# Attention and feed-forward layer: gate, up, query and output products on 16-bit pairs instead of 32-bit pairs

### Which function is being tuned?

```python
xn = layernorm(x)                       # x: 2 x 1024 x 512, f32
q = (xn @ Wq.T)                         # 32 heads of 128, then rotated
k_r = rope(xn @ Wkr.T); c = xn @ Wdk.T  # 8 key and value heads
k = [k_r, c @ Wupk.T]; v = c @ Wupv.T
attn = softmax(causal(q @ k.T * scale))
a = (attn @ v) @ Wo.T                   # Wo: 512 x 4096
f = (silu(xn @ Wg.T) * (xn @ Wu.T)) @ Wd.T   # Wg, Wu: 1792 x 512, f16
out = x + a + f
```

### Which lines change?

Gate and up products take the f16 weights as they come from HBM, against an f16 pair of 512 times the normalised rows (`x16`: GpSimd adds the two fp32r parts to `x32`, ScalarE and VectorE split it). Only the down weights are still cast. Wq and Wo are each read from HBM twice in the first stage, in 12 beats for each chunk: in 16 beats of 1 MB VectorE takes the largest magnitude (`look`), in 32 beats of 512 KB the weights are scaled and split into f16 pairs, which go to HBM. The queries' rows, Wq, the attention output and Wo are then f16 pairs in the second stage. The scale of Wo is taken back where the output product is added to `acc`, that of Wq in the cosine and sine table. Wo has one buffer of two slots in the place of `wo_a` and `wo_b`, and in units of four key blocks PV follows T at a distance of two tiles, not three.

```diff
+BEATS = 12
+LOOKS = [(kind, g) for kind in (QUERY, OUTPUT) for g in range(KVH)]
+KEEPS = [(QUERY, 0), (QUERY, 1), (QUERY, 2), (QUERY, 3), (OUTPUT, 0), (OUTPUT, 1), (OUTPUT, 2), (OUTPUT, 3),
+         (QUERY, 4), (QUERY, 5), (QUERY, 6), (QUERY, 7), (OUTPUT, 4), (OUTPUT, 5), (OUTPUT, 6), (OUTPUT, 7)]
+
+
+def look_at(c, i):
+
+    k = c * BEATS + i
+    return LOOKS[k] if k < len(LOOKS) else None
+
+
+def half_kept(c, i):
+
+    k = c * BEATS + i - len(LOOKS)
+    return KEEPS[k // 2] + (k,) if k >= 0 else None
+
+
+def kept_by(c):
+
+    return max(c * BEATS - len(LOOKS), 0) // 2 * 16
...
-        for j in range(blocks + LAG):
+        lag = LAG - 1 if blocks == AHEAD else LAG
+        for j in range(blocks + lag):
             tiles += [("T", k - 1, j)] * (j < blocks)
-            tiles += [("PV", k - 1, j - LAG)] * (LAG <= j)
+            tiles += [("PV", k - 1, j - lag)] * (lag <= j)
         tiles = tiles[:2 * blocks]
-        first_pv = min(LAG, blocks)
+        first_pv = min(lag, blocks)
...
+        w_fetch = sb("w_fetch", 35 * KB, [P, 2, 4, 512])
+        w_parts = sb("w_parts", 19 * KB, [P, 2, 2, 2, 2, 512], F16)
...
-        ff_w = sb("ff_w", 51 * KB, [P, 2, FFW], F32R)
+        ff_down = sb("ff_down", 51 * KB, [P, 2, C], F32R)
+        x32 = sb("x32", 55 * KB, [P, KC, CHUNK])
         silu = sb("silu", 63 * KB, [P, 512])
         h32 = sb("h32", 65 * KB, [P, 512])
-        ff_raw = sb("ff_raw", 67 * KB, [P, 2, FFW], F16)
+        ff_raw = [sb(f"ff_raw{i}", kb * KB, [P, FFW], F16) for i, kb in enumerate((67, 70, 216, 219))]
+        x16 = sb("x16", 208 * KB, [P, 2, KC, CHUNK], F16)
...
-            def load_ff(c, m, o):
-                wait(sp, down_cast, c * MB + m - 1)
-                sp.dma_start(ff_raw[:, o], a["ffw"][m]).then_inc(ff_loaded[o], 16)
-
-            def fetch_w(c, u):
-                wait(sp, w_kept_lo, c * SPLIT_BLOCKS + u - 1)
-                sp.dma_start(w_raw2[:, u % 2 * 2:u % 2 * 2 + 2], a["wqo"][c * SPLIT_BLOCKS + u])\
-                    .then_inc(w_fetched[u % 2], 16)
-
-            def keep_w(c, u):
-                wait(sp, w_kept_lo, c * SPLIT_BLOCKS + u + 1)
-                sp.dma_start(scr["w"][c * SPLIT_BLOCKS + u].rearrange("p h x d -> p (h x d)"),
-                             stage[:, u % 2 * 2:u % 2 * 2 + 2].bitcast(F32)
-                             .rearrange("p h x d -> p (h x d)")).then_inc(w_kept[u % 2], 16)
+            def load_ff(c, m):
+                k = c * MB + m
+                wait(sp, up_done, k + 1 - FF_SLOTS)
+                wait(sp, down_cast, k + 1 - FF_SLOTS)
+                sp.dma_start(ff_raw[k % FF_SLOTS][:], a["ffw"][m]).then_inc(ff_loaded[k % FF_SLOTS], 16)
+
+            def fetch_w(c, i):
+                k = c * BEATS + i
+                if i < 2:
+                    wait(sp, emptied, c * GROUPS + G_KN)
+                    wait(sp, x_joined, c + 1)
+                wait(sp, w_passed, k - 1)
+                slot = w_fetch[:, k % 2]
+                look, keep = look_at(c, i), half_kept(c, i)
+                if look:
+                    sp.dma_start(slot, a["wqo"][look[0], look[1]]).then_inc(w_fetched[k % 2], 16)
+                else:
+                    kind, g, h = keep
+                    sp.dma_start(slot[:, 0:2], a["wqo"][kind, g, :, h % 2 * 2:h % 2 * 2 + 2]).then_inc(w_fetched[k % 2], 16)
+
+            def keep_w(c, i):
+                kind, g, h = half_kept(c, i)
+                wait(sp, w_passed, c * BEATS + i + 1)
+                sp.dma_start(scr["w"][kind, g, :, h % 2 * 2:h % 2 * 2 + 2].rearrange("p h x d -> p (h x d)"),
+                             w_parts[:, h % 2, 0].rearrange("p h x d -> p (h x d)")).then_inc(w_kept[h % 2], 16)
...
+            def join_x(c):
+
+                wait(pool, emptied, c * GROUPS + G_CT)
+                wait(pool, w_split, len(pieces))
+                wait(pool, x16_split, c)
+                nc.gpsimd.tensor_tensor(x32[:], xT[:, HI].bitcast(F32), xT[:, LO].bitcast(F32), ALU.add)\
+                    .then_inc(x_joined, 1)
...
+            wait(pool, w_scale_ready, 4)
+            nc.gpsimd.tensor_scalar(qtab[:], qtab[:], q_unscale[:, 0:1], None, ALU.mult).then_inc(qtab_scaled, 1)
...
-            def cast_gate_up(c, m, o):
-                wait(act, ff_loaded[o], (c * MB + m + (2 - o)) * 8)
-                wait(act, up_done, c * MB + m - 1)
-                nc.scalar.activation(ff_w[:, o, 0:2 * C], ff_raw[:, o, 0:2 * C], ACT.Copy)\
-                    .then_inc(gate_up_cast, 1)
+            def x_hi(c):
+                wait(act, x_joined, c + 1)
+                wait(act, up_done, c * MB)
+                wait(act, xT_stored, c * 16)
+                nc.scalar.activation(x16[:, HI], x32[:], ACT.Copy, scale=X_SCALE).then_inc(x16_hi, 1)
...
+                nc.scalar.activation(w_parts[:, p, 0, :, HI], w_fetch[:, k % 2, 0:2], ACT.Copy,
+                                     scale=w_scale[:, kind:kind + 1]).then_inc(w_kept_hi, 1)
...
-                nc.vector.tensor_tensor(h32[:], ring[2 + o][:], silu[:], ALU.mult).then_inc(h_ready, 1)
+                nc.vector.scalar_tensor_tensor(h32[:], ring[2 + o][:], 1.0 / X_SCALE, silu[:], ALU.mult, ALU.mult)\
+                    .then_inc(h_ready, 1)
...
+            def x_lo(c):
+                wait(dve, x16_hi, c + 1)
+                nc.vector.scalar_tensor_tensor(x16[:, LO], x32[:], X_SCALE, x16[:, HI], ALU.mult, ALU.subtract)\
+                    .then_inc(x16_split, 1)
...
-            def keep_lo(c, m, p):
-                wait(dve, w_kept_hi, c * SPLIT_BLOCKS + m + 1)
-                nc.vector.tensor_tensor(stage[:, 2 * p:2 * p + 2, LO], w_raw2[:, 2 * p:2 * p + 2],
-                                        stage[:, 2 * p:2 * p + 2, HI].bitcast(F32), ALU.subtract)\
-                    .then_inc(w_kept_lo, 1)
+            def keep_lo(c, i):
+                kind, g, h = half_kept(c, i)
+                wait(dve, w_kept_hi, h + 1)
+                nc.vector.scalar_tensor_tensor(w_parts[:, h % 2, 0, :, LO], w_fetch[:, (c * BEATS + i) % 2, 0:2],
+                                               w_scale[:, kind:kind + 1], w_parts[:, h % 2, 0, :, HI],
+                                               ALU.mult, ALU.subtract).then_inc(w_passed, 1)
+
+            def look(c, i):
+
+                kind, g = look_at(c, i)
+                k = c * BEATS + i
+                wait(dve, w_fetched[k % 2], (k // 2 + 1) * 16)
+                nc.vector.tensor_reduce(w_tops[:, kind, g:g + 1], w_fetch[:, k % 2].rearrange("p h d -> p (h d)"),
+                                        AX.X, ALU.max, apply_absolute_value=True).then_inc(w_passed, 1)
...
+            def weight_scales(kind):
+
+                top, ready = w_top[:, kind:kind + 1], 4 * kind
+                wait(dve, w_top_loaded, kind * 16 + 16)
+                nc.vector.tensor_reduce(top, every_w[:], AX.X, ALU.max).then_inc(w_scale_ready, 1)
+                wait(dve, w_scale_ready, ready + 1)
+                nc.vector.tensor_scalar(top, top, TINY, 1.0 / W_TOP, ALU.max, ALU.mult).then_inc(w_scale_ready, 1)
+                wait(dve, w_scale_ready, ready + 2)
+                nc.vector.reciprocal(w_scale[:, kind:kind + 1], top).then_inc(w_scale_ready, 1)
+                if kind == QUERY:
+                    nc.vector.tensor_scalar(q_unscale[:], top, 1.0 / X_SCALE, None, ALU.mult).then_inc(w_scale_ready, 1)
...
+                    if 1 <= m < 1 + BEATS:
+                        look(c, m - 1) if look_at(c, m - 1) else keep_lo(c, m - 1)
...
-                wait(pe, gate_up_cast, c * MB + m + 1)
-                wait(pe, h_ready, c * MB + m - 1)
+                k = c * MB + m
+                wait(pe, ff_loaded[k % FF_SLOTS], (k // FF_SLOTS + 1) * 16)
+                wait(pe, h_ready, k - 1)
+                if first:
+                    wait(pe, x16_split, c + 1)
                 for side, done in ((0, gate_done), (1, up_done)):
                     if first:
                         wait(pe, emptied, c * GROUPS + GROUPS - RING + 2 * side + o + 1)
-                    w = ff_w[:, o, side * C:(side + 1) * C]
+                    w = ff_raw[k % FF_SLOTS][:, side * C:(side + 1) * C]
                     for i in range(2 * KC):
                         mm = nc.tensor.matmul(ring[2 * side + o][:], w[:, (i // 2) * P:(i // 2 + 1) * P],
-                                              xT[:, i % 2, i // 2], start=(i == 0), stop=(i == 2 * KC - 1))
+                                              x16[:, i % 2, i // 2], start=(i == 0), stop=(i == 2 * KC - 1))
...
-                                              ff_w[:, o, 2 * C:3 * C],
+                                              ff_down[:, o],
...
-                    g = n // TB % KVH
-                    nc.scalar.activation(oT[:, HI], ob[:], ACT.Copy, scale=o_scale[:, g:g + 1]).then_inc(oT_hi, 1)
+                    nc.scalar.activation(oT[:, HI], ob[:], ACT.Copy, scale=1.0 / P_SCALE).then_inc(oT_hi, 1)
...
```

(141 more changed lines are left out.)

89 lines of the change are left out of this document (45 added, 44 removed).

### What does the profiler show before the change?

The page is one execution under the profiler, slowest core; times in us unless marked ns, Lnnn a source line. Parts: engine busy times, 40 slices in busy tenths (PEclk is TensorE's granted clock), DMA queues, the critical chain, the costliest instruction groups (busy, mean ns, idle before and its releaser), DMA issues.

```text
span 2341.5 us, 33555 instructions
## 1 busy us (share of the span) xinstructions
PE 2294.6 (98%) x11776; PEld 1811.7 (77%) x11776; DVE 1517.8 (65%) x3651; ACT 1161.8 (50%) x2236; POOL 953.2 (41%) x803
## 2 busy tenths in 40 slices
PE   8999999998999999999999999999999999999998
PEld 6888888886777777777777777778777777777776
DVE  5453444435767676767777776777676767677765
ACT  3544535254555455545555545555454555454544
POOL 3010010103545454545454554545454545454542
PEclk9999999999999999999999999999999999999999
DMA  7665757787121212130312242321212121312110
GB/s 261 231 235 182 279 184 276 245 307 262 46 92 45 100 46 100 37 107 30 109 52 93 81 153 79 111 89 48 99 37 99 46 100 37 108 34 103 36 51 22
DMA packets 87622, 272.18 MB, mean 116 GB/s; under 512 B 8992, under 2 KB 25376, under 8 KB 76448
## 3 DMA queue, kind: packets, MB, share of 16 engines
q1 hardware_dynamic: 85344, 265.85, 32.7%
q10 hardware_dynamic: 2112, 4.19, 0.5%
HBM read 194.51 MB, written 75.50 MB: 115 GB/s over the span
## 4 chain that ended last, share of the span: by engine, by line
PE 84%; DVE 6%; issue 4%; ACT 3%; DMA 2%; POOL 1%; DVEq 0%; ACTq 0%
PE ob L1253 16%; PE scores L1227 15%; PE qb L1207 14%; PE ob L1268 11%; PE ptb L1239 10%; PE ring L973 7%; PE ring L956 7%; PE down L982 3%; PE ring L1008 2%; DMA ff_raw<-in_ffw 1%; DVE pT L1161 1%; DVE q_sin L1155 1%; DVE q_sin L1156 1%; ACT short_prob L1091 1%; DVE q_cos L1157 1%
## 5 line engine op out<-in xcount | busy, mean ns | idle before, releaser
L1106 ACT ACTIVATE pT<-ptb 128x512 f16<-128x512 f32 x576 | 334.3, 592 | 437.6 <-PE ptb L1239 434.7
L1161 DVE SCALAR_TENSOR_TENSOR pT<-ptb,pT 128x512 f16<-128x512 f32 x576 | 390.5, 688 | 85.3 <-ACT pT L1106 80.7
L1253 PE MATMUL ob<-pT,v 128*128 128x512 f16 x1728 | 437.2, 380 | 0.0
L1207 PE MATMUL qb<-xT,wq 128*128 128x512 f32 x1488 | 399.2, 412 | 0.0
L1076 POOL TENSOR_TENSOR q_cos<-q_cos,q_sin 128x512 f32<-128x512 f32 x124 | 160.0, 1290 | 527.8 <-DVE q_cos L1157 527.8
L1070 POOL TENSOR_TENSOR long_prob<-long_prob,rinv 128x384 f32<-128x384 f32 (+3 forms) x256 | 304.5, 1200 | 165.1 <-DVE rinv L1185 163.6
L1227 PE MATMUL scores<-kT,late_qT 128*128 128x384 f32 (+3 forms) x1536 | 347.5, 361 | 7.9 <-DVE nmax L1138 7.0
L1070 POOL TENSOR_TENSOR short_prob<-short_prob,rinv 128x512 f32<-128x512 f32 (+3 forms) x256 | 278.0, 1092 | 187.3 <-DVE rinv L1185 183.6
L1207 PEld LDWEIGHTS qb<-xT,wq 128*128 128x128 f32 x1488 | 278.8, 188 | 70.7
L1227 PEld LDWEIGHTS scores<-kT,late_qT 128*128 128x128 f32 x1536 | 264.1, 188 | 36.5 <-POOL late_qT L1080 11.7
L1091 ACT ACTIVATE long_prob<-long_prob,nmax 128x384 f32<-128x384 f32 (+3 forms) x256 | 204.9, 801 | 175.3 <-DVE nmax L1138 172.8
(11 more groups left out here) (110 smaller groups left out, 3042.2 us busy)
## 6 DMA issues: line engine op xcount, KB each, us to landing
wq<-w_parts SPq DMA_DIRECT2D x126, 512.0 KB, 3.7
w_parts<-stage SPq DMA_DIRECT2D x32, 1024.0 KB, 4.9
ff_raw<-in_ffw SPq DMA_DIRECT2D x56, 384.0 KB, 3.8
k_parts<-stage SPq DMA_DIRECT2D x128, 128.0 KB, 2.5
w_raw<-in_wqo SPq DMA_DIRECT2D x32, 512.0 KB, 5.8
kT<-k_parts SPq DMA_DIRECT2D x32, 512.0 KB, 6.1
wo_a<-w_parts SPq DMA_DIRECT2D x16, 1024.0 KB, 7.9
wo_b<-w_parts SPq DMA_DIRECT2D x16, 1024.0 KB, 6.8
```

The source lines that it names most:

```text
L1106: nc.scalar.activation(pT[:, t % 4, HI], ptb[t % 2][:], ACT.Copy, scale=P_SCALE).then_inc(pT_hi, 1)
L1161: nc.vector.scalar_tensor_tensor(pT[:, t % 4, LO], ptb[t % 2][:], P_SCALE, pT[:, t % 4, HI], ALU.mult, ALU.subtract).then_inc(pT_split, 1)
L1207: mm = nc.tensor.matmul(bank[:], w_q[:, w, k], x2T[:, x, p, k], start=(k == 0 and m == 0), stop=(k == KC - 1 and m == len(PASSES) - 1))
L1253: mm = nc.tensor.matmul(ob[:], v16[e % 2][:, x, j], pT[:, t % 4, y], start=(j == 0 and (x, y) == (HI, HI)), stop=(is_last(kind, n, j) and ...
```

### How long did it take before?

| | before |
|---|---|
| time, median of 3 runs | 2344.32 us (2342.07 to 2345.93) |
| profiled execution, its own time | 2343.28 us |
| its span | 2341.5 us |
| PE busy (matmul) | 2294.6 us (98%) |
| PE weight load busy | 1811.7 us (77%) |
| DVE busy | 1517.8 us (65%) |
| ACT busy | 1161.8 us (50%) |
| POOL busy | 953.2 us (41%) |
| granted TensorE clock | 0.998 |
| HBM read, written | 194.51 MB, 75.50 MB |

### What did the forecast say?

TensorE was taken to bound both stages: 2344 us less 42 for f16 matmuls, plus 4 given back (some 2 for alternating types, some 2 for new waits), gave 2306 us, range 2294 to 2325.

### What happened to the run time?

The kernel now needs 2.6% less time.

| | before | after |
|---|---|---|
| time, median | 2344.22 us (2342.07 to 2345.93) | 2282.54 us (2281.05 to 2282.79) |
| ratio | | 0.9735, 95% interval 0.9722 to 0.9748 |
| span of the profiled execution | 2341.5 us | 2280.6 us |
| PE busy, PE weight load busy | 2294.6, 1811.7 us | 2238.7, 1461.6 us |
| DVE, ACT, POOL busy | 1517.8, 1161.8, 953.2 us | 1574.2, 1108.8, 974.3 us |

The change made the kernel 61.7 us faster, against 38 forecast and 50 at the far end of the range. Before, the first query product starts at 553.5 us, so the feed-forward and key stage takes 24% of the span and not 20.

A forecast was written before the change was run, and what follows sets the result against it.

The forecast's parts named there:

- The step that named the bound: Both stages: TensorE, busy 98% of the span, bounds them; matmul count is kept, so the distance between starts counts.
- The step that sized a matmul: Gate and up, query and output products: 3968 matmuls turned to f16 save 0.0105 us each, 42 us.
- The step on new waits: Where rows are split and where values follow transposes sooner: a few new waits give back some 2 us.
- The step on the casts: Feed-forward blocks: gate and up casts leaving ScalarE save nothing, since TensorE hardly waited for them.
- The rival that was feared: Feed-forward looks: 1 MB fetches take 11.6 us against 8.4, costing 51 us, so 2357; slower by over 0.2% had 0.08.

### Why the kernel got faster, and by more than forecast

**The main cause** is the type of the pairs on an engine that was busy 98% of the span. At 512 columns TensorE starts an f16 matmul every 0.216 us and an fp32r one every 0.227, and fp32r groups pay more beside that. With the output product alone on f16 pairs the kernel took 22.3 us less, with the query product alone 24.7, with gate and up alone (and four slots for their weights) 10.3. With the distance between transposes and value products put back to three tiles, the changed kernel took 8.1 us more. Together that is 65.4 us, more than the 61.7 measured: the query product alone and gate and up alone each shortened the last feed-forward chunk, by 5.5 and 7.2 us, and it is shortened only once, by 8.5. In the attention units a round of eight units (the blocks of query rows of one key/value head) went from 110.27 to 107.17 us; the output product gave 1.17 of that, the query product 1.30, the order of the value products 0.53, and 0.10 is left, in which lies the one buffer for Wo, not tried alone. Sixteen rounds are 50 of the 61 us by which the spans differ. Extra DMA reads of 48 MB put back into the changed kernel cost nothing.

**The step that named the bound** held: TensorE sets the time, the matmuls stay as many (11776), and what counts is the distance of their starts. It was 0.227 us for fp32r and 0.216 for f16 at 512 columns, in the kernel and on TensorE alone.

**The step that sized a matmul missed low.** It took 0.0105 us for each of 3968 matmuls, 42 us (the two distances that it read, 0.227 and 0.217, differ by 0.010), and gave some 2 back where f16 gate and up products alternate with fp32r down products. For gate and up that held: 896 x 0.0105 less 2 is 7.4 us, and 56 blocks at 0.133 us less are 7.4. The 3072 query and output products were the term that was too small: 32 us, and they gave 20.8 + 18.7 = 39.5, at 0.0135 us for each query matmul and 0.0122 for each output matmul. That makes 46.9 us instead of 40.

The difference is what an fp32r group pays beside its own pace. TensorE alone needed 3.20 us for four transposes and 12 fp32r matmuls, 0.04 more than 4 x 0.109 + 12 x 0.227, and 3.03 with f16, nothing more; twelve f16 and twelve fp32r took 5.37, 0.05 more than their paces. In a round of the kernel before, an fp32r group follows transposes in 18 places and f16 in 16. With the output product alone on f16 it is 11 and 20, so 7 x 0.04 less 4 x 0.05, 0.08 us of the 0.11 that the distance left unexplained. With the query product alone it is 18 and 14, so 0.10 of 0.24; the rest was not taken apart. Gate and up gained such a switch in each block, since the down products stay fp32r. Weight loads fit to that, though no run isolates them: one took 98 ns in f16 and 188 in fp32r, which is longer than a transpose's 109 ns to the next start. The Trainium skill, TensorE: Matmul & The Clock Gate, Weight-path perf modes, says that fast weight load is on for 128 weights of a type other than FP32 and measured it at about twice as fast; this trace agrees, with 188 ns against 98, if fp32r counts as FP32 there, which no run here tests. The Trainium skill, TensorE: Matmul & The Clock Gate, Back-to-back issue gap, gives an isolated gap of N / 2.4 + 2.5 ns for a warm clock, 216 ns at 512 columns, and about 131 ns for a sustained stream: the f16 matmuls of this case keep the first also in long groups (0.216 us at a granted clock of 0.999) and never came near the second, and the fp32r ones stay at 0.227.

**The step on new waits had the wrong sign in its second half.** It gave back some 2 us for waits where the rows are split and where values follow transposes sooner, in units of four key blocks. The rows took 2 us by themselves: the gate products of the first chunk start at 70.8 instead of 68.8. The sooner values cost nothing and gave time: with their distance put back to three tiles the changed kernel took 8.1 us more (2290.6 against 2282.5) and a round 0.53 more. TensorE had stood 0.54 us in front of the fourth transpose tile, once in each round, until VectorE had split the second. The trace of before had it too, 15 times 0.3 us by its waits from 600 to 2240 us, and the timeline shows that each costs more than the list says (1465.48 to 1466.38, 0.90 us, where four transposes take 0.36 to 0.44):

```profile
PE ptb L1239 <- DVE pT L1161: 4.4, 15, 0.3
```

```profile
1465.48 0.60 PE L1239 MATMUL ptb<-ident,short_prob 128*128 128x128 f32 x4
1466.38 0.66 PE L1239 MATMUL ptb<-ident,short_prob 128*128 128x128 f32 x4 [0.30 <-DVE pT L1161]
```

This is 8.5 us in 16 rounds, the largest term of the error.

**The step on the casts missed.** It held that dropping ScalarE's gate and up casts saves nothing, as TensorE hardly waited for them. Over the whole span the wait was 0.9 us by name, but in the last chunk late casts also delayed what came behind: TensorE waited there for 5.4 us in all, after the change for 1.3. And the casts were late since their weights were: before, ScalarE stood 15.8 us in that chunk's casts until the loads landed. From before, one such wait and what it moved, on to the hidden block for which TensorE waited 3.31 us:

```profile
539.86 1.06 ACT L698 ACTIVATE ff_w<-ff_raw 128x1024 fp32r<-128x1024 f16 x1 [1.85 <-DMA ff_raw<-in_ffw]
542.42 1.22 DVE L917 TENSOR_TENSOR stage<-w_raw,stage 128x1024 fp32r<-128x1024 f32 x1 [3.69 <-ACT stage L719]
543.56 2.04 DVE L889 TENSOR_REDUCE v_top<-every_top 128x8 f32<-128x1024 f32 x1
545.99 0.69 DVE L803 TENSOR_TENSOR h<-ring,silu 128x512 f32<-128x512 f32 x1
```

The last chunk follows these waits of ScalarE: 15.8 us and 140.9 before, 15.3 and 140.4 with the output product alone changed, 11.5 and 135.4 with the query product alone, none and 133.7 with gate and up alone (at unchanged traffic, with 0.4 us of waits in TensorE's feed-forward blocks and 1.9 in the value products ahead of them), none and 132.4 after. Whether the missing cast or the four slots in the place of two did it is open, and so is why the query product alone shortened the waits.

**The clock** is the last term: before, its lower level was granted for about 10 us, from the last down products to the first score products, and after the change for about 3.5 there and 3.5 near 2216 us. Windows of before, then of after (PE, PEld, DVE, ACT, POOL busy and counts, PEclk, DMA share, GB/s):

```profile
540.00:560.00 20.00, 16.69 (x67) 13.19 (x66) 11.63 (x18) 6.62 (x10) 1.27 (x1) 0.91 0.60 215
560.00:580.00 20.00, 16.79 (x61) 12.75 (x60) 12.63 (x29) 7.35 (x14) 16.32 (x14) 0.83 0.84 297
```

```profile
530.00:550.00 20.00, 18.15 (x82) 9.86 (x81) 14.22 (x22) 6.45 (x9) 2.98 (x3) 1.00 0.43 146
550.00:570.00 20.00, 15.31 (x64) 8.07 (x63) 14.20 (x41) 7.26 (x17) 15.80 (x14) 0.91 0.66 238
2210.00:2230.00 20.00, 17.29 (x86) 11.72 (x84) 11.33 (x30) 9.85 (x19) 9.95 (x7) 0.91 0.04 14
```

A mean of 0.91 over 20 us is some 3.5 us at 1.2 instead of 2.4 GHz, 0.83 is 6.8. In both kernels it came behind or beside idle time of TensorE (3.31 us in front of the last down products before, 2.63 near 2215 after). Half of the 3.4 us that fell away, 1.7, is what it can have given. That the change brought this is not shown: with three tiles of distance and all else as in the changed kernel, the profiled execution was granted 1.00 in all these places.

Together: 46.9 + 8.5 for the order + about 5 for the stalls of the last chunk (8.5 less 1.9 for its 14 blocks and 1.7 for the clock) + 1.7 for the clock, less 2 us for joining the rows, is 60 of 61 us.

**The rival that was feared**, fetches of 1 MB that come late, did not come: they landed in 5.6 us where the two slots allow 8.4 (two blocks of 5.4 less a look of 2.4), VectorE waited for them twice, 2.8 us in all, and the look of 2.28 us left VectorE 1.03 us idle in the block.

### What carries over to other kernels?

Where TensorE is busy all the time, price a change of operand type by whole groups, with the groups in front and behind: at 512 columns f16 against fp32r gave 0.011 us a matmul, and 0.04 to 0.05 us more for each place where an fp32r group of twelve no longer followed transposes or f16. Look for a wait that comes back in every round, however short the waits list says it is, and measure it from start to start in the timeline; here 0.54 us in one unit of eight was worth 8 us. A stall that is small over the whole span can sit in one chunk, so read that chunk by itself, and follow it past the engine that it names: here it went from TensorE over VectorE and ScalarE to loads that landed late.

### What did the runs show of the hardware that was not expected?

- An fp32r matmul behind f16 has its first start 0.03 us after the last f16 one and its second 0.42 us later, and the next few come at 0.224 to 0.236 before the pace settles at 0.227. The same steps stand in the kernel and on TensorE alone.
- Behind transposes, the first f16 matmul shows 0.216 us to the next start like any other; the first fp32r one starts 0.03 us after the last transpose and shows 0.31 to 0.32.
- 48 MB more HBM reads beside 2.28 ms of matmuls changed a round by less than 0.01 us.
